# Gather stage of a graph layer: two sets of PSUM sums, an arm of TensorE's program for each, cleared by VectorE

### Which function is being tuned?

```python
x = x + gnn(layernorm(x))                # the part below
x = x + ffn(layernorm(x))                # 8 experts, 2 per node

xp = (x @ W).reshape(N, H, C)            # N = 3125, H = 4, C = 256
e = leaky_relu(a_src[src] + a_dst[dst], 0.2)
ee = exp(e - segment_max(e, dst)[dst])
alpha = ee / segment_sum(ee, dst)[dst]
out = segment_sum(xp[src] * alpha[:, :, None], dst)   # the Gather stage
out = relu(out.reshape(N, H * C) + bias)
```

### Which lines change?

`main_ps` and `small_ps` get two banks; block b uses bank b % 2. PE no longer starts a sum with `start=True`: every matmul adds, and DVE writes zeros into a bank after it has copied it out. PE's program has one arm for each bank, chosen per visit, and waits for the count of cleared banks. DVE's copy of visit v's block comes six visits behind the visit for which it builds weights (`LAG`). `O` has eight slots (two of them in unused parts of `gram`), `pk16` four. The loops of PE and DVE are unrolled over four groups of four visits in place of two; POOL's gathers are written out without a loop, take their indices straight from `srcT`, and have a bound: from visit 8 on, edges that lie outside the visit's block get an index past the last node and are not fetched.

```diff
+def steps_of_four(eng, n, body):
+
+    for i in range(4):
+        body(i, i // 2, i % 2, i)
+    with eng.Fori(1, n // 4) as m:
+        for r in range(4):
+            body(4 * m + r, 2 * m + r // 2, r % 2, r)
...
+                        off, later = mT[:, RING:VISITS, 0], slice(RING, VISITS)
+                        link(dve.tensor_scalar(off, dlocT[:, later], 0.0, None, ALU.is_lt))
+                        link(dve.scalar_tensor_tensor(off, dlocT[:, later], float(ROWS), off, ALU.is_ge, ALU.add))
+                        link(dve.scalar_tensor_tensor(srcT[:, later], off, float(FAR), srcT[:, later], ALU.mult, ALU.add))
...
-            rows = sbuf(c, "rows", [P, 8, 2, D], F16)
-
-            O = sbuf(c, "O", [P, 4, 1 + 2 * HEADS, P], F16)
+            rows = sbuf(c, "rows", [P, RING, 2, D], F16)
+
+            own_slots = sbuf(c, "O", [P, RING - 2, 1 + 2 * HEADS, P], F16)
+
+            def O(n, w):
+
+                if n < RING - 2:
+                    return own_slots[:, n, w, :]
+                i, k = (KD - 1, w) if w < KD - 1 else (KD - 2, w - KD + 1)
+                return gram[:, n - RING + 2, i, k * P:(k + 1) * P]
             pk = sbuf(c, "pk", [P, 2, 4, PACK])
-            pk16 = sbuf(c, "pk16", [P, 2, 4, 1 + WIDE], F16)
-            idx = sbuf(c, "idx", [P, 2, 4], I32)
-            main_ps = psum(c, "main_ps", [P, D])
-            small_ps = psum(c, "small_ps", [P, 512])
-            s_idx, s_done, s_pk, s_seen = sem("ms_idx"), sem("ms_done"), sem("ms_pk"), sem("ms_seen")
+            own_pk16 = sbuf(c, "pk16", [P, 2, 4, 1 + WIDE], F16)
+
+            def pk16(r):
+
+                if r < 2:
+                    return own_pk16[:, r, :, :]
+                return gram[:, r - 2, KD - 2, 2 * P:2 * P + 4 * (1 + WIDE)].rearrange("k (v n) -> k v n", v=4)
+            zero = sbuf(c, "zero", [P, 1])
+            main_ps = psum(c, "main_ps", [P, 2, D])
+            small_ps = psum(c, "small_ps", [P, 2, 512])
+            s_done, s_pk, s_seen, s_take = sem("ms_done"), sem("ms_pk"), sem("ms_seen"), sem("ms_take")
             s_oh, s_hi, s_lo = sem("ms_onehot"), sem("ms_hi"), sem("ms_lo")
-            s_row = [sem(f"ms_row{k}") for k in range(8)]
+            s_row = [sem(f"ms_row{k}") for k in range(RING)]
             GROUPS = VISITS // 4
             with nc.Block() as block:
                 @block.gpsimd
                 def _(pool):
-                    def body(i, j, p):
-                        sl = slice(4 * i, 4 * i + 4) if isinstance(i, int) else bass.ds(4 * i, 4)
-                        if not early(i, 2):
-                            for k in range(4):
-                                wait_apart(pool, s_met, s_row[4 * p + k], 16 * j)
-                        pool.tensor_copy(idx[:, p, :], srcT[:, sl]).then_inc(s_idx, 1)
-                        wait_apart(pool, s_met, s_idx, i + 1)
-                        for k in range(4):
-                            if not early(i, 2):
-                                wait_apart(pool, s_met, s_done, 4 * i - 7 + k)
-                            pool.indirect_dma_start(
-                                out=rows[:, 4 * p + k, :, :].rearrange("k n d -> k (n d)"), out_offset=None, in_=xp_d[:, :],
-                                in_offset=bass.IndirectOffsetOnAxis(ap=idx[:, p, k:k + 1], axis=0)).then_inc(s_row[4 * p + k], 16)
                     pool.wait_ge(s_out[0], 32 * (BLOCKS - BLOCKS // 2))
                     pool.wait_ge(s_out[1], 32 * (BLOCKS // 2))
-                    steps(pool, GROUPS, body)
+                    bound = nc.alloc_register(mybir.EngineType.Pool, "last_node")
+                    pool.reg_mov(bound, NODES - 1)
+                    for v in range(VISITS):
+                        k = v % RING
+                        if v >= RING:
+                            wait_apart(pool, s_met, s_done, v - RING + 1)
+                        pool.indirect_dma_start(
+                            out=rows[:, k, :, :].rearrange("k n d -> k (n d)"), out_offset=None, in_=xp_d[:, :],
+                            in_offset=bass.IndirectOffsetOnAxis(ap=srcT[:, v:v + 1], axis=0),
+                            bounds_check=bound, oob_is_err=False).then_inc(s_row[k], 16)
...
+                    def clear(bank):
+                        dve.tensor_copy(of_bank(main_ps, bank), zero[:, :].broadcast_to([P, D]))
+                        dve.tensor_copy(of_bank(small_ps, bank)[:, 0:WIDE], zero[:, :].broadcast_to([P, WIDE])).then_inc(s_seen, 1)
+
+                    def take(b, bank):
 
                         for n in range(2):
                             half = slice(n * 512, (n + 1) * 512)
                             a = acc[:, b, half] if isinstance(b, int) else acc[:, bass.ds(b, 1), half].squeeze(1)
-                            dve.tensor_copy(a, main_ps[0:ROWS, half]).then_inc(s_seen, 1)
-                        dve.tensor_copy(at(sacc, b), small_ps[0:ROWS, 0:2 * SUMS]).then_inc(s_seen, 1)
-
-                    dve.memset(pk16[:, :, :, PACK:], 0.0)
-
-                    def body(i, j, p):
+                            dve.tensor_copy(a, of_bank(main_ps, bank)[0:ROWS, half])
+                        dve.tensor_copy(at(sacc, b), of_bank(small_ps, bank)[0:ROWS, 0:2 * SUMS]).then_inc(s_take, 1)
+
+                    def takes(us, done, flags):
+
+                        block_at, last_at, bank_at, _ = flags
+                        with dve.If(last_at(us[0]) + last_at(us[1]) > 0):
+                            for n, u in enumerate(us):
+                                wait_apart(dve, s_met, s_done, done + n)
+                                with dve.If(last_at(u) == 1):
+                                    take(block_at(u), bank_at(u))
+                                    wait_apart(dve, s_met, s_take, done + n)
+                                    clear(bank_at(u))
+                                with dve.Else():
+                                    dve.nop().then_inc(s_take, 1)
+                        with dve.Else():
+                            dve.nop().then_inc(s_take, 2)
+
+                    def body(i, j, p, r):
                         sl = slice(4 * i, 4 * i + 4) if isinstance(i, int) else bass.ds(4 * i, 4)
                         if not early(i, 2):
-                            dve.wait_ge(s_done, 4 * (i - 1))
-                        dve.tensor_copy(pk16[:, p, :, 0:PACK], PK[:, sl, :]).then_inc(s_pk, 1)
+                            wait_apart(dve, s_met, s_lo, 4 * (i - 1))
                         dve.tensor_copy(pk[:, p, :, :], PK[:, sl, :]).then_inc(s_pk, 1)
-                        block_at, last_at = visit_word(dve, words, 1, i)
-                        dve.wait_ge(s_pk, 2 * i + 2)
+                        if not early(i, 4):
+                            wait_apart(dve, s_met, s_done, 4 * (i - 3))
+                        dve.tensor_copy(pk16(r)[:, :, 0:PACK], PK[:, sl, :]).then_inc(s_hi, 1)
+                        if not early(i, 1):
+                            flags = visit_word(dve, words, 1, i - 1)
+                        dve.wait_ge(s_pk, i + 2)
                         for k in range(4):
-                            v = 4 * i + k
-                            if not early(i, 1):
-                                dve.wait_ge(s_done, v - 3)
-                            dve.tensor_scalar(O[:, k, 0, :], iota16[:, :], pk[:, p, k, 0:1], None,
+                            v, n = 4 * i + k, 4 * p + k
+                            if not early(i, 2):
+                                dve.wait_ge(s_done, v - RING + 1)
+                            dve.tensor_scalar(O(n, 0), iota16[:, :], pk[:, p, k, 0:1], None,
                                               ALU.is_equal).then_inc(s_oh, 1)
                             dve.wait_ge(s_oh, v + 1)
                             for h in range(HEADS):
-                                ins = dve.tensor_scalar(O[:, k, 1 + h, :], O[:, k, 0, :], pk[:, p, k, 1 + h:2 + h],
+                                ins = dve.tensor_scalar(O(n, 1 + h), O(n, 0), pk[:, p, k, 1 + h:2 + h],
                                                         None, ALU.mult)
                             ins.then_inc(s_hi, 1)
-
-                            if k % 2 == 1 and not early(v, 2):
-                                with dve.If(last_at(k - 1) + last_at(k) > 0):
-                                    for u in (k - 1, k):
-                                        wait_apart(dve, s_met, s_done, v + u - k - 1)
-                                        with dve.If(last_at(u) == 1):
-                                            take(block_at(u))
-                                        with dve.Else():
-                                            dve.nop().then_inc(s_seen, 3)
-                                with dve.Else():
-                                    dve.nop().then_inc(s_seen, 6)
-                    steps(dve, GROUPS, body)
+                            if k % 2 == 1 and not early(v, LAG + 1):
```

(91 more changed lines are left out.)

### Where does the old version spend its time?

The page is one execution under the profiler, slowest core; times in us unless marked ns, Lnnn a source line. Parts: engine busy times, 40 slices in busy tenths (PEclk is TensorE's granted clock), DMA queues, the critical chain, the costliest instruction groups (busy, mean ns, idle before and its releaser), DMA issues. The chain is left out here.

```text
span 2461.7 us, 54240 instructions
## 1 busy us (share of the span) xinstructions
PE 2016.9 (82%) x14842; PEld 1339.6 (54%) x14843; DVE 1520.5 (62%) x4465; ACT 1120.2 (46%) x2399; POOL 719.5 (29%) x940
## 2 busy tenths in 40 slices
PE   5788896666678888888888858886499999999997
PEld 3455554444356767676666645554245454545553
DVE  6776665777766666666666669997754434434333
ACT  3333431111056667667666656663344434434332
POOL 1001000000045555555555521110233333333222
PEclk9999997555799999999999979998699999999999
DMA  6333343331058888888888867775555566565542
GB/s 244 101 111 112 113 153 91 135 128 67 1 207 293 286 294 303 283 296 298 285 294 300 296 210 214 228 215 169 222 199 204 191 238 216 169 219 169 171 155 83
DMA packets 142178, 490.03 MB, mean 199 GB/s; under 512 B 23439, under 2 KB 23647, under 8 KB 139949
## 3 DMA queue, kind: packets, MB, share of 16 engines
q0 software_dynamic: 99168, 347.42, 43.4%
q1 hardware_dynamic: 42933, 141.59, 16.3%
HBM read 418.95 MB, written 81.27 MB: 203 GB/s over the span
## 5 line engine op out<-in xcount | busy, mean ns | idle before, releaser
L1039 PE MATMUL main_ps<-rows,O 128*128 128x256 f16 x4992 | 615.5, 282 | 125.4 <-DVE acc L975 63.0
L1022 ACT ACTIVATE O<-O,pk 128x128 f16<-128x128 f16 x1664 | 503.6, 388 | 242.5 <-DVE O L992 215.3
L1039 PEld LDWEIGHTS main_ps<-rows,O 128*128 128x128 f16 x4992 | 477.1, 101 | 221.1 <-issue 80.9
L961 POOL DMA_INDIRECT rows<-projected,idx x416 | 395.7, 951 | 321.2 <-PE small_ps L1044 199.1
L1768 PE MATMUL pj_ps<-gram,xsT 128*125 128x512 f16 x1200 | 289.0, 401 | 48.1 <-ACT xsT L397 47.8
L996 DVE TENSOR_SCALAR O<-O,pk 128x128 f16<-128x128 f16 x1664 | 314.0, 269 | 14.9 <-DVE O L992 0.2
L1719 PE MATMUL x_h<-w_p,gram 128*128 x1344 | 303.3, 383 | 14.8 <-ACT gram L1672 8.3
L1734 PE MATMUL x_o<-w_p,gram 128*128 x1344 | 308.0, 379 | 1.4 <-ACT gram L1688 1.4
L1768 PEld LDWEIGHTS pj_ps<-gram,xsT 128*125 128x125 f16 x1200 | 169.2, 144 | 156.1 <-ACT xsT L397 56.0
L1719 PEld LDWEIGHTS x_h<-w_p,gram 128*128 128x128 f16 x1344 | 130.7, 98 | 164.9 <-issue 22.9
L1734 PEld LDWEIGHTS x_o<-w_p,gram 128*128 128x128 f16 x1344 | 129.2, 98 | 147.1 <-issue 1.6
(11 more groups left out here) (341 smaller groups left out, 2667.7 us busy)
## 6 DMA issues: line engine op xcount, KB each, us to landing
w_f<-in_L_ffn_W_dram SPq DMA_DIRECT2D x14, 2048.0 KB
b_t<-in_L_ffn_b_dram SPq DMA_DIRECT2D x56, 512.0 KB
projected_f<-xp_f POOLq DMA_DIRECT2D x25, 500.0 KB, 3.7
projected<-xp POOLq DMA_DIRECT2D x25, 500.0 KB, 4.8
out_dram<-n_x POOLq DMA_DIRECT2D x25, 500.0 KB, 8.0
x_after_gnn_normed<-PK POOLq DMA_DIRECT2D x25, 500.0 KB, 4.4
xt<-in_x_dram SPq DMA_DIRECT2D x24, 512.0 KB, 3.4
n_own<-projected_f SPq DMA_DIRECT2D x24, 512.0 KB, 6.6
```

The costliest lines, as they stand in the source:

```text
L961: pool.indirect_dma_start(out=rows[:, 4 * p + k, :, :].rearrange("k n d -> k (n d)"), out_offset=None, in_=xp_d[:, :], in_offset=bass.Indi ...
L1022: ins = act.activation(O[:, k, 1 + HEADS + h, :], O[:, k, 0, :], ACT.Copy, scale=pk[:, p, k, w:w + 1])
L1039: pe.matmul(main_ps[:, h * C:(h + 1) * C], O[:, k, 1 + HEADS * a + h, :], rows[:, 4 * p + k, b, h * C:(h + 1) * C], start=first and h % 2 ...
```

### How fast was the old version?

| | before |
|---|---|
| median of 3 runs | 2465.07 us (2464.52 to 2466.43) |
| the profiled execution's own time | 2463.65 us |
| its span | 2461.7 us, mean granted PE clock 0.901 |
| PE / DVE / ACT / POOL busy | 2016.9 / 1520.5 / 1120.2 / 719.5 us |
| first and last matmul into `main_ps` begin at | 701.6 and 1443.7 us |
| these matmuls | 4992, busy 615.5 us |
| gathers on POOL (L961) | 416, 944 ns each in the median |

### Faster or slower?

Change in run time: +1.8%.

The changed kernel takes 2507.72 us in the median of eight runs (2500.52 to 2517.66), the kernel before 2465.96 us on the same chips: the ratio is 1.0176, with a 95% interval of 1.0156 to 1.0197. It is 42 us slower, where 82 us less had been forecast.

What follows compares the result with a forecast made beforehand. The prediction took the gathers' DMA transfers to bound the changed stage at 655 us; with 5 us for first clears it falls from 742 to 660 us, 82 us less, the rest unchanged: 2383 us, range 2340 to 2432 us.

Steps and rivals of the forecast that it cites:

- The wait that the change removes: PE's wait for DVE's copy of a finished block, 63.0 us in 18 waits, goes entirely with two banks.
- eight slots of weights let DVE run ahead: In the changed stage, DVE was to run ahead through copies and clears; no time was given for this.
- The way to a slower kernel: DVE's longer program stalls on jumps, 1 us for each of 208 pairs: stage near 790 us, end 2515 us; chance 0.10.
- The limit that was to hold the rest: Gather transfers in the changed stage: some 205 MB at a DMA share around 0.93 take 655 us.
- first reading: In the stage before the change, POOL waits 199.1 us for PE to free a row buffer.
- The outside edges: Gathers in the stage: without these edges some 205 MB of 218 MB are left, 669 us at 306 GB/s.
- The clock and PE's own waits: In the stage, granted clock 0.93 to 0.94 makes visits about 600 us; PE's 39.8 us of issue waits stay: 640 us.

### Why was the prediction wrong?

The forecast was 2383 us; the kernel took 2508 us, 42 us more than before. Point by point:

**The wait that the change removes.** The prediction took away PE's 63.0 us of waits for DVE's copy of a finished block. That was right: no such wait is left in the trace after.

**The main cause: DVE's loop became too long.** The prediction said that eight slots of weights let DVE run ahead, and it had no term for DVE's program in the sum: this is the step that failed. The change grew DVE's loop from 209 to 520 instructions, and DVE then waits for its own instructions at every jump back: 5.3 us at the one that ends at 1023.1 us, and 2.9 us more right after it. By its mean steps DVE then needs 30.6 us for the 16 visits of an iteration, where 16 visits of PE are 21.6 us (16 x 1.35), so it wins no lead that could bridge the stall: at that jump it had finished its last visit at 1017.8 us, and PE was through with it 3 us later. PE idled 4.9 us there, and came back at a granted clock of 0.50. Over the visits from 16 to 399 PE lost 206 us against 1.35 us a visit, and 139 us of them came ahead of visits whose weights had been written less than 0.3 us before (33 of 171 us in the kernel before). With only DVE's loop cut back to 269 instructions and all else kept, the kernel took 2417.1 us, 91 us less; with only PE's loop cut back it took 2512.0 us; and the old kernel with nothing but a long DVE loop of 815 instructions was 19 us slower than itself. During the stage 141 packets of instructions were loaded in 700 us on the queue that had 3 before, and 8 with the short loop in 660 us.

The Trainium skill, on its page "Runtime: NRT & Kernel Launch", section "Instruction fetch mechanics", says that most engines hold 512 instructions, TensorE 2048, and that a taken branch to a target outside of what is held waits for a transfer. These runs agree: DVE loops of 520 and 815 instructions stalled, those of 209 and 269 did not, and with PE's loop at 663 the other instruction queue loaded 6 packets in 700 us. No run has a DVE loop between 269 and 520 instructions, so where the limit lies is not measured.

**The way to a slower kernel was named, but with the wrong jumps.** The prediction named as the strongest way to a slower kernel, which it gave 0.10, a DVE that stalls on its jumps, at 1 us for each of 208 pairs of visits. The engine was right; the place was not. The stalls are few and long: 24 jumps back, and each adds some 6.8 us to DVE ((7.2 - 2.35) + (2.97 - 0.97) us by its mean steps), 164 us in all; 91 us came back when the loop was cut, and then another limit held. The sum of that rival was off as well: 550 us of work and 208 us of stalls make a stage of 758 us, not 790, and an end near 2481 us. That the 2515 us named for it lie close to the 2508 us measured is luck.

**The limit that was to hold the rest.** The prediction let the transfers hold the stage at 655 us. With DVE's loop short the stage took 696 us at a DMA share of 0.84 to 0.89 in its full windows, which looks like that limit; yet with half of the bytes the kernel took 2426.5 us, no less. With half of the gathers issued the stage fell to 636 us and the kernel to 2362.2 us. So the gathers set it, but not by their bytes, and not by rows that come late, which lay ready 3.2 us before PE took them (median): about once for every four gathers POOL pauses and PE stands still with its inputs there. Why is open. This term is the other 34 us of the miss (2417 - 2383). The prediction's first reading, that POOL waits 199.1 us for PE, has the same flaw: of these 137 waits in the kernel before, 100 ended over 1.5 us after the release that the profile names, and a true wait ends 0.76 us after it.

**The outside edges.** The prediction counted 13 MB less as time. With the short loop the kernel took 2417.1 us without and 2431.7 us with these edges, with overlapping intervals: little or nothing, and not the 46 us that the bytes alone would say.

**The clock and PE's own waits.** The prediction kept the clock at 0.93 to 0.94, and PE's 39.8 us of issue waits because each visit still jumps. The clock followed the stalls, 0.86 in a bad window after and 0.98 with the short loop. The issue waits were 30.7 us after, but the jumps are not their reason: with the short loop they were 49.3 us, and 0.5 us when half of the gathers were left out and every jump kept. Without PE's words and arms the kernel with the short loop took 2424.5 us, no less.

### What carries over to other kernels?

When a change unrolls a loop or adds branches to it, count the instructions of the loop on each engine before and after, and look in the trace for instruction packets in the steady part and for long issue waits at the loop's first instruction. An engine with slack can become the bottleneck by its code alone, while its busy share hardly moves (DVE 0.64 of the stage before, 0.65 after). And a busy DMA share near 0.9 together with another engine's regular rhythm is not yet a limit by bytes: halve the bytes and the issues apart before pricing either, and look whether what that engine delivers is late at all.

### What did the hardware show that was not expected?

With all gathers issued and DVE's loop short, POOL issues a gather of 128 rows in 0.99 us and begins the next 0.30 us later, mostly three or four times running; then come 1.4 to 1.8 us of pause, much the same with half of the bytes. The profile's release for that pause, PE, had come 3.4 us before in the median. In these pauses other engines stop too: nearly all stops of PE of over 0.3 us in the midst of a visit (51 of 54) overlap them, and with half of the gathers issued there were none. And PE, after 4.89 us without work at a jump of the changed kernel's DVE loop, ran at 0.50 of its clock for some 10 us, so that a short starvation cost more than its length.
